# Recurrent layer's output scaled and rounded by ScalarE, one add-and-subtract rounding, norm statistics between the sums, zero halves of the queries written by ScalarE

### What does this kernel compute?

```python
x = x + _L0_ffn_ref(_layernorm(x), factors, bias)        # one 256x256 product
x = x + _L1_attn_ref(_layernorm(x), ...)                 # recurrent layer
x = x + _L1_xattn_ref(_layernorm(x), ctx_2048, ...)      # int8-like cross attention

def _L1_attn_ref(hidden_states, ...):
    x = to_fixed(hidden_states)                          # round(x * 256) / 256
    i = (x @ w_i) * s_i
    f = sigmoid((x @ w_f) * s_f)
    g = (x @ w_g) * s_g
    i = (1.0 - f) * i
    _, h = lax.associative_scan(combine, (f, i), axis=1)
    rms = h * rsqrt(mean(h * h) + EPS)
    o = rms * g_norm_w * (g * sigmoid(g))
    return to_fixed((o * s_o) @ w_o.T)
def _L1_xattn_ref(x, cond, ...):
    q = _fq_sym((x @ Wq + bq) * scale)   # 16 heads of 16
    ...
```

### Which lines change?

The last sums of the layer before (`C_x`) and of the recurrent layer (`D_x`) are each followed by the statistics of the tile before. The input of the recurrent layer is rounded by one instruction per tile that adds and subtracts MAGIC/256. At the output, ScalarE writes scale times PSUM plus MAGIC/256 into `d_y`, and VectorE subtracts MAGIC/256 and adds to the stream in one instruction. The zeros are four ScalarE instructions of 64x4096: one ahead of the output root, one behind the output tiles, two behind the root of norm 4. GpSimd's two memsets of 64x8192 are gone.

```diff
+MAGIC8 = MAGIC / 256
@@ gpsimd
+            pool.memset(eps[:, 2:3], MAGIC8).then_inc(S("eps"), 1)
...
-            for s in range(2):
-                pool.wait_ge(S("E_0"), 2 + s)
-                r = slice(64 * (1 - s), 64 * (1 - s) + 64)
-                pool.memset(e_q4T[r, s, :, :], 0.0).then_inc(S("E_0"), 1)
-
-            pool.wait_ge(S("E_0"), 4)
@@ tensor
-            pe.wait_ge(S("E_0"), 4)
+            pe.wait_ge(S("E_q0"), 4)
@@ scalar
-            act.wait_ge(S("D_ms"), 1)
-            act.activation(d_r[:, 1, :], d_r[:, 0, :], ACT.Sqrt, bias=eps[:, 0:1]).then_inc(S("D_sd"), 1)
-
+            def e_zero(s, c):
+                r = slice(64 * (1 - s), 64 * (1 - s) + 64)
+                act.activation(e_q4T[r, s, 4 * c:4 * c + 4, :].rearrange("p i n -> p (i n)"),
+                               const("one")[r].to_broadcast([64, 4 * TOK]), ACT.Copy,
+                               scale=0.0).then_inc(S("E_q0"), 1)
+
+            act.wait_ge(S("D_hh"), 4)
+            e_zero(0, 0)
+            act.wait_ge(S("D_r"), 1)
+            act.activation(d_r[:, 1, :], d_r[:, 0, :], ACT.Sqrt, bias=eps[:, 0:1]).then_inc(S("D_y"), 1)
+            act.wait_ge(S("D_r"), 2)
+            for t in range(NT):
+                act.wait_ge(S("D_oP"), t + 1)
+                if t >= 2:
+                    act.wait_ge(S("D_x"), t - 1)
+                act.activation(d_y[:, t % 2, :], bank(4 + t % 4)[:, 0:D], ACT.Identity, bias=eps[:, 2:3],
+                               scale=d_r[:, 2, t:t + 1]).then_inc(S("D_y"), 1)
+            e_zero(0, 1)
             norm_sd(4)
+            e_zero(1, 0)
+            e_zero(1, 1)
             norm_T(4)
@@ vector, norm_rows
-                if k in (0, ROUND, ROUND + 1):
+                if k == 0:
                     for t in range(NT):
                         i = dve.bn_stats(st[:, t, :], xs[:, t, :])
...
                     for t in range(NT):
-                        i = dve.tensor_scalar(hrow[:, t, :], hrow[:, t, :], 256.0, MAGIC, ALU.mult, ALU.add)
-                    link(i)
-                    for t in range(NT):
-                        dve.tensor_scalar(hrow[:, t, :], hrow[:, t, :], MAGIC, 1.0 / 256, ALU.subtract,
-                                          ALU.mult).then_inc(S("ln_row"), 1)
+                        dve.tensor_scalar(hrow[:, t, :], hrow[:, t, :], MAGIC8, MAGIC8, ALU.add,
+                                          ALU.subtract).then_inc(S("ln_row"), 1)
@@ vector, behind the sums of C_x
+                if t:
+                    norm_stats("C_x", t - 1)
+            link(norm_stats("C_x", NT - 1))
@@ vector, output of the recurrent layer
-                              1.0 / D, None, ALU.mult).then_inc(S("D_ms"), 1)
-            dve.wait_ge(S("D_sd"), 1)
-            link(dve.reciprocal(d_r[:, 2, :], d_r[:, 1, :]))
-            link(dve.tensor_scalar(d_r[:, 0, :], d_r[:, 2, :], 256.0, None, ALU.mult))
-            for t in range(NT):
-                dve.wait_ge(S("D_oP"), t + 1)
-                y = d_y[:, t % 2, :]
-                link(dve.tensor_scalar(y, bank(4 + t % 4)[:, 0:D], d_r[:, 0, t:t + 1], MAGIC, ALU.mult, ALU.add))
-                link(dve.tensor_scalar(y, y, MAGIC, 1.0 / 256, ALU.subtract, ALU.mult))
-                dve.tensor_tensor(xs[:, t, :], xs[:, t, :], y, ALU.add).then_inc(S("D_x"), 1)
+                              1.0 / D, None, ALU.mult).then_inc(S("D_r"), 1)
+            dve.wait_ge(S("D_y"), 1)
+            dve.reciprocal(d_r[:, 2, :], d_r[:, 1, :]).then_inc(S("D_r"), 1)
+            for t in range(NT):
+                dve.wait_ge(S("D_y"), t + 2)
+                dve.scalar_tensor_tensor(xs[:, t, :], d_y[:, t % 2, :], MAGIC8, xs[:, t, :], ALU.subtract,
+                                         ALU.add).then_inc(S("D_x"), 1)
+                if t:
+                    norm_stats("D_x", t - 1)
+            link(norm_stats("D_x", NT - 1))
```

More of the change, by code:

```diff
@@ L95, in program @@
         idb = sb("idb", [P, P], BF16)
-        eps = sb("eps", [P, 2])
+        eps = sb("eps", [P, 3])
         st = sb("st", [P, NT, 6])
@@ L1035, in norm_T @@
                     copy(hT[:, 0, 512 * c:512 * c + 512], bank(n), "hT")
-            act.wait_ge(S("eps"), 2)
+            act.wait_ge(S("eps"), 3)
             norm_sd(0)
```

### What does the profiler show before the change?

The page is one execution under the profiler, slowest core; times in us unless marked ns, Lnnn a source line. Parts: engine busy times, 40 slices in busy tenths (PEclk is TensorE's granted clock), DMA queues, the critical chain, the costliest instruction groups (busy, mean ns, idle before and its releaser), DMA issues.

```text
span 732.5 us, 14667 instructions
## 1 busy us (share of the span) xinstructions
PE 560.3 (76%) x5683; PEld 353.9 (48%) x5717; DVE 514.3 (70%) x1005; ACT 362.7 (50%) x707; POOL 145.3 (20%) x212
## 2 busy tenths in 40 slices
PE   4977889794998669737588677677767446999997
PEld 3434456564776534626355333333335413555555
DVE  4373554667356589988899999999994746644454
ACT  2334558345664042104699999999992111111110
POOL 1052240040001308364011111111110023311100
PEclk9999999996899879667799999999997658999999
DMA  6600000120000000000290545455550517677721
GB/s 214 230 0 1 1 2 1 32 85 0 4 3 2 0 1 0 0 1 0 70 426 24 81 94 100 89 96 98 93 95 14 202 37 285 276 283 289 301 97 58
DMA packets 71043, 67.52 MB, mean 92 GB/s; under 512 B 60992, under 2 KB 65600, under 8 KB 66496
## 3 DMA queue, kind: packets, MB, share of 16 engines
q1 hardware_dynamic: 70208, 63.97, 28.6%
q0 software_dynamic: 768, 2.62, 1.3%
HBM read 50.58 MB, written 2.36 MB: 72 GB/s over the span
## 4 chain that ended last, share of the span: by engine, by line
PE 50%; DVE 23%; issue 11%; ACT 8%; DMA 5%; POOL 2%; SPq 0%; ACTq 0%; DVEq 0%; POOLq 0%
PE ps L483 39%; ACT ar L1174 4%; DVE ar L1581 3%; DMA ar<-ar 3%; PE ps L491 3%; PE ps L831 2%; PE ps L578 2%; ACT ar L318 2%; DVE ar L320 1%; PE ps L699 1%; ACT ar L1025 1%; POOL ar L399 1%; DMA ar<-in_ctx 1%; DVE hrow L1248 1%; PE ps L920 1%
## 5 line engine op out<-in xcount | busy, mean ns | idle before, releaser
L483 PE MATMUL ps<-ar 128*128 128x16 f16 (+13 forms) x3898 | 324.3, 288 | 79.2 <-ACT ar L318 30.5
L483 PEld LDWEIGHTS ps<-ar 128*128 128x128 f16 (+5 forms) x3932 | 183.3, 127 | 196.4 <-issue 90.0
L1581 DVE TENSOR_REDUCE ar<-ps 128x1 f32<-128x1024 f32 x128 | 154.3, 1221 | 4.5 <-PE ps L483 3.2
L1174 ACT ACTIVATE ar<-ps,ar 128x1024 uint16<-128x1024 f32 x128 | 153.6, 1202 | 6.6 <-POOL ar L459 3.0
L1025 ACT ACTIVATE ar<-ps 128x512 f32<-128x512 f32 (+3 forms) x76 | 44.5, 628 | 49.4 <-PE ps L940 26.2
L459 POOL TENSOR_SCALAR ar<-ar 128x1 f32<-128x1 f32 x128 | 33.9, 264 | 173.8 <-DVE ar L1581 173.8
L831 PE MATMUL ps<-idb,ar 128*128 128x128 bf16 x608 | 55.3, 220 | 1.9 <-ACT ar L1174 1.5
L1071 ACT ACTIVATE ar<-ps,ar 128x128 f32<-128x128 f32 x128 | 34.7, 382 | 38.7 <-DVE ar L1346 38.7
L1346 DVE TENSOR_REDUCE ar<-ps 128x8 f32<-128x1024 f32 x16 | 19.6, 1224 | 39.1 <-PE ps L483 39.1
L1662 DVE COPY ar<-ps 128x256 f32<-128x256 f32 x24 | 10.2, 424 | 51.2 <-PE ps L920 51.2
L475 POOL DMA_INDIRECT ar<-h_dram,toki x16 | 23.9, 1497 | 103.5 <-DVE pw L1699 76.2
(11 more groups left out here) (193 smaller groups left out, 795.1 us busy)
## 6 DMA issues: line engine op xcount, KB each, us to landing
ar<-in_experts SPq DMA_DIRECT2D x23, 1152.0 KB, 7.4
W<-in_experts SPq DMA_DIRECT2D x6, 1152.0 KB, 7.8
ctx_place<-in_experts SPq DMA_DIRECT2D x3, 1152.0 KB, 9.0
W<-in_w SPq DMA_DIRECT2D x1, 3264.0 KB, 11.3
ar<-in_factors SPq DMA_DIRECT2D x1, 2048.0 KB, 8.1
ar<-ar SPq DMA_TRANSPOSE x104, 2.5
xs<-in_x SPq DMA_DIRECT2D x1, 1024.0 KB, 5.8
ar<-in_ctx SPq DMA_DIRECT2D x1, 1024.0 KB, 8.6
```

Of the source, the lines that this page charges most:

```text
L483: return pe.matmul(o, l, r, start=start, stop=stop, **kw)
L1174: act.activation(e_u[:, n % NU, :], bank(2 * (n % 3), 2), ACT.Exp, bias=e_bi[:, n:n + 1], scale=e_sq[:, t, h:h + 1], accum_out=e_sum[:, n: ...
L1581: dve.tensor_reduce(e_nm[:, n:n + 1], bank(2 * (n % 3), 2), AX.X, ALU.max, negate=True).then_inc(S("E_nm"), 1)
```

### How long did it take before?

| what | value |
|---|---|
| median of 3 runs | 735.1 us |
| profiled execution, its span | 734.26 us, 732.5 us |
| granted TensorE clock, mean | 0.915 |
| PE, DVE, ACT, POOL busy | 76%, 70%, 50%, 20% |
| chain that ended last, whole kernel | PE 50%, DVE 23%, issue 11%, ACT 8%, DMA 5% |
| norm 3: 16 transposes of the rows, L491 | from 263.21 us, 3.44 us |
| before norm 4: 16 transposes of values, L765 | from 318.37 us, 1.89 us |
| norm 4: last 14 transposes of the rows, L491 | from 332.55 us, 3.25 us |
| norm 4: copies of `hT` by ACT, L1025 | 0.60 us each, the first from 333.92 us |
| ACT idle before the root of norm 4, L1029 | 16.54 us |

### What was predicted before the run?

Between 254 and 340 us the chain of waits was taken to run mostly through VectorE, in series with short TensorE stretches. Savings of 1.7 + 1.9 + 1.9 + 2.6 + 6.9 - 3.7 = 11.3 us gave 723.8 us, range 720.5 to 727.5.

### Faster or slower?

Run time went down by 1.2%.

The changed kernel takes 727.22 us (median of 4 runs, 723.69 to 728.58) against 734.99 us before (4 runs, 733.97 to 736.38): a ratio of 0.9879, 95% interval 0.9857 to 0.9901, so 7.8 us faster. The forecast was 723.8 us, within 720.5 to 727.5.

A forecast was written before the change was run, and what follows sets the result against it.

The forecast's parts named there:

- this stall of 6.9 us: Rows of norm 4: 9.54 us while the memsets run, 2.67 us undisturbed; 6.9 us saved without memsets.
- norm 3: statistics and rounding pass: Norm 3: one pass fewer saves 1.7 us; statistics of all but two tiles move into VectorE gaps, saving 1.9 us.
- output tiles, up to the value transposes: Output: with scaling on ScalarE, VectorE keeps up and its last sum follows the last product by about 1 us; 1.9 us saved.
- from there to the root of norm 4: Statistics of norm 4 vanish under the output and the value transposes; 2.6 us saved.
- first row to the queries: price of the fills: Behind norm 4's root: last two fills hold ScalarE 7.1 us, hT's first copy comes late, query product waits; 3.7 us lost.
- The other side: Broadcast-input fills over 10 us each would hold up norm 4 by over 25 us, about 745 us; slower by over 0.2%: 0.02.

The follow-up runs named there:

- before, third constant alone: Kernel before with only a third 128x1 constant written by GpSimd at the start and ScalarE waiting for three: 737.79 us against 739.06, ratio 0.999.
- before, norm 3 edits alone: Kernel before with only norm 3's statistics moved between the sums and its rounding done in one pass: 735.97 us, ratio 0.9971.

### Why was the prediction right, and which of its terms were not?

**The main cause.** The forecast said that GpSimd's two memsets of 64x8192, 6.93 us each, hold up VectorE's rows of norm 4, and that this stall of 6.9 us is the largest term. It is. With the memsets alone replaced by fills at moments when ScalarE is idle, and all else as before, the kernel took 729.96 against 736.84 us (ratio 0.9911, interval 0.988 to 0.9942), and the time from the first row of norm 4 to the first instruction on the queries fell from 13.88 to 6.83 us. With the memsets put back into the changed kernel in place of its fills it took 732.04 us against 724.99 for the changed kernel, and the stretch below was 5.0 us longer. In the trace of before one row, which takes 0.4 us elsewhere, shows 7.08 us. Not all of VectorE's work is held up: under the same memsets its eight statistics took 2.70 us, as at norm 3, where no memset runs (2.71 us). The Trainium skill, page "SBUF — State Buffer", section "Who interferes with whom", states that VectorE in a 2-port mode, which `tensor_scalar` can enter, and GpSimd take a shared pair of ports for a whole instruction, and that the later one fully blocks. The trace agrees: with the memsets back in the changed kernel, the transposes of the first two rows start at 319.79 and 326.80 us, and the memsets end at about 319.6 and 326.6 us.

**The terms, by the traces.** The stretch from the product behind norm 2 to VectorE's first instruction on the queries. "Hidden fills" are the same four ScalarE instructions, but none behind the root of norm 4:

| kernel | stretch, us | its start, us |
|---|---|---|
| before | 93.96 | 244.80 |
| before, third constant alone | 93.73 | 245.96 |
| before, norm 3 edits alone | 90.05 | 246.56 |
| before, hidden fills for memsets | 86.95 | 247.37 |
| changed, memsets back | 87.83 | 244.46 |
| changed | 82.79 | 250.01 |
| changed, again | 82.96 | 246.09 |
| changed, fills earlier | 77.54 | 246.26 |

| part | forecast, us | measured, before to after, us |
|---|---|---|
| norm 3: statistics and rounding pass | -3.6 | 22.50 to 18.64: -3.86 |
| output tiles, up to the value transposes | -1.9 | 19.51 to 17.63: -1.88 |
| from there to the root of norm 4 | -2.6 | 5.94 to 3.15: -2.79 |
| first row to the queries: stall gone | -6.9 | 13.88 to 6.83 (hidden fills alone): -7.05 |
| first row to the queries: price of the fills | +3.7 | 6.83 to 11.23: +4.40 |
| sum | -11.3 | -11.18 |

The first three were read rightly: the statistics fit the gaps between VectorE's sums, the rounding pass was on the path, and with scaling on ScalarE (0.57 us a tile) VectorE keeps up with TensorE's 0.86 us a tile. In the third, two side effects that the forecast did not have nearly cancel: the value transposes ran at a granted clock of 1.00 in place of 0.50 and took 1.07 in place of 1.89 us; and the second fill, 3.61 us, ended 0.6 us after the aggregates did and delayed the root by that. TensorE's idle time ahead of the value transposes was shorter, 1.12 in place of 2.97 us, but that this gave the better clock is not shown: with hidden fills alone they also took 1.07 us, behind 3.60 us of idle time. The parts do not add up in any order. With the memsets put back the changed kernel's stretch is 6.1 us below the one before, hardly more than the first two parts, so the third is worth its 2.8 us only once the stall is gone.

**Where it failed: the price of the fills.** The forecast had the last two fills hold ScalarE for 7.1 us and cost 3.7 us. The 7.10 us are right, and so is the wait: the query product started 7.47 us behind the first row of norm 4, and 3.72 us behind it when the same fills stood earlier, 3.75 us. What was left out is TensorE's clock. In the kernels without this wait the transposes of the rows run at a granted clock of 0.50 to 0.58, and it rises inside the product, which shows 0.61 to 0.85 and takes 3.07 to 2.22 us. With the wait, 3.44 us of idle time lie between the two, and the product runs at 0.53 and takes 3.65 us, in both profiles of the changed kernel. So the fills cost more than the wait, and how much more depends on where the clock would have risen: 11.23 - 6.83 = 4.4 us between the first row and the queries against the kernel before with hidden fills (product 2.79 us), 11.23 - 6.05 = 5.2 us against the changed kernel with the fills earlier (product 2.22 us). The term was 0.7 to 1.5 us too small. It is not the stall that set the product's clock: behind it the product took 3.07 us before and 2.34 us with the memsets back. With three of the four fills ahead of the output root and none behind the root of norm 4, the changed kernel took 723.5 us, 1.5 us less by the medians and 3.5 us by the ratios to before (0.9795 and 0.9842), and its stretch was 5.3 us shorter.

**Where the remaining gain went.** The first comparison gave 7.8 us and not 11.3. The profiled pair shows 11.2 us less in the changed stretch and 5.2 us more ahead of it, in code that did not change. This pair is one execution of each kernel, and the changed one, at 728.58 us, is the slowest of its four. Between 60 and 80 us the granted clock was 0.91 before and 0.83 after, between 100 and 120 us 1.00 and 0.83. This is not the change's doing, as far as three things show: the kernel before with the third constant alone has a ratio of 0.999 (0.9958 to 1.0022), the eight profiles start that stretch anywhere between 244.46 and 250.01 us, and in the changed kernel's second profile it starts at 246.09 us. Compared anew, the changed kernel came out at 0.9842 (0.9791 to 0.9893), which is 723.4 us of 734.99. The intervals of the two comparisons overlap, so the times alone do not tell a gain of 7.8 us from one of 11. The Trainium skill, page "TensorE: Matmul & The Clock Gate", section "Part 1: The HAM clock gate", states that the window by which the clock is granted is free-running, so that one kernel differs from run to run. Executions of one kernel do differ here, by more than I allowed for: 23 of the kernel before lay between 734.0 and 742.3 us, the shortest with a mean granted clock of 0.915 and the longest with 0.903. That a free-running window is the reason, no run here shows. The forecast's range was made for errors of its terms and not for this scatter, and the first median lay only 0.3 us inside its upper end: that it fell inside was in part luck.

**The other side.** Fills three times as dear as copies, over 10 us each, were named as the way to a slower kernel. One fill of 64x4096 took 3.61 us against an estimate of 3.5 from the 1.01 us that a copy of 64x1024 takes: (3.61 - 1.01) / 3072, or 0.85 ns for each further element, so the broadcast input made it no dearer to speak of. By the Trainium skill, page "ScalarE: Activation LUTs", section "Step-by-step: what each stage is for", an element costs 0.833 ns whatever the function; the trace agrees.

### What carries over to other kernels?

A slow GpSimd instruction that touches nothing VectorE needs can still be the longest wait on VectorE's path: look for one VectorE instruction many times its usual length, and for a GpSimd instruction that ends where it ends. When work is moved to an idle engine, put it into that engine's idle time and not behind the instruction that the path comes back to, and price a wait of TensorE with the slower product that can follow it. Where single executions scatter by 1%, compare the same stretch of several traces: here it repeats within 0.3 us where the kernel is the same in it.

### What did the runs show that I had not expected?

- Each memset held one row, and how long depends on when the rows begin. In the kernel before they began near the end of the first memset and took 9.54 us; with the statistics done earlier they began 3.8 us before that end and took 12.89 us, for the same memsets.
- Behind 3.44 us of idle time TensorE's next product of 8 matmuls took 3.65 us. Straight behind the transposes it took 2.22 to 3.07 us, so the clock added 0.6 to 1.4 us to the wait.
- The first 245 us, which are unchanged, vary by 5.5 us between the eight profiles, and what lies behind the stretch by 6.9 us. The median of before moved from 734.99 to 739.06 and 736.84 us between comparisons. The last two were made on different chips, so how much of that is the chip's is open.
